# Order of the initial loads in a three-layer attention kernel: stacks ahead of the bulk loads

**Trace summary.** How to read it: one execution, slowest core, us unless ns; L and a number is a source line. 1 busy time by engine, 2 the same in 40 slices (tenths; PEclk the granted TensorE clock), 3 DMA queues, 4 the chain that set the end, 5 groups by cost and what they waited for, 6 DMA issues and landing times.

```text
span 1140.4 us, 26181 instructions
## 1 busy us (share of the span) xinstructions
PE 1031.0 (90%) x10112; PEld 757.9 (66%) x10112; DVE 826.9 (73%) x1889; ACT 696.2 (61%) x1400; POOL 433.0 (38%) x377
## 2 busy tenths in 40 slices
PE   2789999999999999999999999999899999999984
PEld 1577766666777766666677776666677876666642
DVE  2657787677777887777777778777777788777662
ACT  2256666566656576666665666666666667666563
POOL 3114434433324344434333344433423344444322
PEclk8699999999999999999999999999999999999998
DMA  7744242223453422323446233222453442323200
GB/s 146 174 76 67 49 71 44 38 48 67 95 84 76 80 45 45 51 39 63 79 85 112 49 60 64 38 39 48 81 89 77 90 71 39 57 39 56 40 20 19
DMA packets 82370, 74.50 MB, mean 65 GB/s; under 512 B 11668, under 2 KB 82116, under 8 KB 82116
## 3 DMA queue, kind: packets, MB, share of 16 engines
q1 hardware_dynamic: 82248, 72.83, 35.4%
HBM read 17.54 MB, written 4.20 MB: 19 GB/s over the span
## 4 chain that ended last, share of the span: by engine, by line
PE 56%; DVE 22%; DVEq 6%; DMA 4%; ACT 4%; issue 4%; SPq 2%; POOL 1%; ACTq 1%; POOLq 0%
PE pj L539 13%; PE po L696 10%; DVE rowmax L947 9%; PE pj L547 7%; PE mb L648 5%; DVEq L878 5%; PE eb L680 4%; PE pj L706 3%; DMA stack<-len_bias 3%; DVE xn L1013 2%; DVE y L975 2%; ACT probs L811 2%; PE mb L644 2%; DVE stats L983 2%; PE eb L674 2%
## 5 line engine op out<-in xcount | busy, mean ns | idle before, releaser
L811 ACT ACTIVATE probs<-eb 128x512 f32<-128x512 f32 (+1 forms) x768 | 417.4, 563 | 301.1 <-PE eb L680 165.5
L947 DVE TENSOR_REDUCE rowmax<-mb 128x2 f16<-128x512 f32 x512 | 339.6, 693 | 98.6 <-PE mb L648 87.2
L648 PE MATMUL mb<-stack 65*128 65x256 f16 x1024 | 198.6, 275 | 19.9 <-DVE rowmax L947 14.9
L444 POOL TENSOR_TENSOR hl<-qk,hl 128x512 f16<-128x512 f32 x96 | 113.6, 1183 | 235.4 <-ACTq L795 235.2
L680 PE MATMUL eb<-stack 66*128 66x256 f16 x1024 | 196.6, 273 | 5.3 <-DMA stack<-negmax 1.5
L696 PE MATMUL po<-probs,vt 128*32 128x256 f32 x3072 | 193.9, 370 | 1.0 <-ACT probs L811 1.0
L944 DVE TENSOR_REDUCE blockmax<-mb 128x3 f16<-128x384 f32 x256 | 138.5, 556 | 65.5 <-PE mb L645 58.4
L462 POOL TENSOR_TENSOR rstd<-var_eps,minus_half 128x2 f32<-128x2 f32 x64 | 44.8, 700 | 285.0 <-DVE var_eps L988 285.0
L648 PEld LDWEIGHTS mb<-stack 65*128 65x128 f16 x1024 | 87.1, 98 | 86.1 <-DVE rowmax L947 51.0
L696 PEld LDWEIGHTS po<-probs,vt 128*32 128x32 f32 x3072 | 80.9, 110 | 68.6 <-issue 28.4
L680 PEld LDWEIGHTS eb<-stack 66*128 66x128 f16 x1024 | 95.0, 98 | 26.8 <-ACT probs L811 12.5
(11 more groups left out here) (107 smaller groups left out, 1822.5 us busy)
## 6 DMA issues: line engine op xcount, KB each, us to landing
stack<-hl SPq DMA_DIRECT2D x384, 128.0 KB, 4.1
stage<-in_xT SPq DMA_DIRECT2D x16, 256.0 KB, 3.3
x<-in_x SPq DMA_DIRECT2D x16, 256.0 KB, 2.8
stage<-in_ctxT SPq DMA_DIRECT2D x16, 256.0 KB, 3.5
out_y<-xn SPq DMA_DIRECT2D x16, 256.0 KB, 2.2
rows_sb<-in_rows SPq DMA_DIRECT2D x1, 1408.0 KB, 8.3
w_sb<-in_weights SPq DMA_DIRECT2D x1, 1280.0 KB, 11.6
stack<-negmax SPq DMA_DIRECT2D x48, 8.0 KB, 1.8
```

The lines of the kernel that those rows point to most:

```text
L444: pool.tensor_tensor(hl[u % 2][:, side, 1], qk[u % 2][:, side], hl[u % 2][:, side, 0], ALU.subtract).then_inc(lo_ready, 1)
L648: mm = pe.matmul(dst[:, t * SEQ:(t + 1) * SEQ], st[rws, 0, h, t * P:(t + 1) * P], st[rws, 1, h, :], start=True, stop=True)
L811: act.activation(probs[g % 2][:, h % HG, 0:cols_used], eb[n % 2][:, 0:cols_used], ACT.Exp, scale=SCALE).then_inc(probs_ready, 1)
L947: dve.tensor_reduce(most[:, :, h], src[:].rearrange("p (t k) -> p t k", t=ST), AX_X, ALU.max).then_inc(mb_free, 1)
```

**Old kernel.**

| | before |
|---|---|
| median of 3 runs, us | 1142.4 (1141.61 to 1144.14) |
| profiled execution: its own time, us | 1142.74 |
| profiled execution: span, us | 1140.4 |
| TensorE matmul busy, us | 1031.0 (90%) |
| VectorE busy, us | 826.9 (73%) |
| ScalarE busy, us | 696.2 (61%) |
| GpSimd busy, us | 433.0 (38%) |
| granted TensorE clock, mean | 0.978 |

**Reference program.**

```python
# layers 1 and 2 (the first causal, on x; the second on the context)
Q, K, V = (einsum('bsd,hdk->bhsk', src, W) * m for src, W in ((x, Wq), (kv, Wk), (kv, Wv)))
energy  = einsum('bhsk,bhtk->bhst', Q, K)
lengths = sum(energy[:, :, 0, :] != 0, axis=-1)
energy  = where(cols >= lengths, -inf, energy)     # and the causal mask in layer 1
z  = einsum('bhst,bhtk->bhsk', softmax(energy / sqrt(dk)), V) * m
x1 = layernorm(x + z)
# feed-forward block behind layer 2
x3 = layernorm(x2 + (relu(x2 @ fc1.T + b1) * mask0 @ fc2.T + b2) * mask0)
# layer 3: keys with key_value_mask == 0 get -inf
out = layernorm(x3 + attention(x3 @ Wq.T + bq, ctx @ Wk.T + bk, ctx @ Wv.T + bv) @ Wo.T + bo)
```

**Change tried.** The queue's order of transfers changes, two constants and the key mask move from the group of constants to the rest, the rows of ones of stacks 1 and 2 are written by VectorE and GpSimd instead of being copied, the key bias is computed in slot 3 and stored in slot 4, and TensorE's wait for weights and constants is divided among its first steps.

```diff
-        CONSTS = 6
-        REST = 3
+        CONSTS = 4
+        REST = 5
 # SyncE, make_stack(u)
+                if u < STACKS:
+                    sp.wait_ge(rows_set, u + 1)
+                    sp.wait_ge(rows_set_pool, u + 1)
...
                 else:
+                    sp.wait_ge(bias_stored, 16)
                     src = bias_d[batch_of(u)]
 # SyncE, initial loads
             for n in range(FIRST_SPLITS):
                 load_split_weights(n)
             for dst, src in (
-                (headsel[:], headsel_in), (iota[:], iota_in),
-                (ident[:], ident_in), (ident16[:], ident16_in), (causal[:], causal_in), (key_rows_sb[:], key_rows),
+                (headsel[:], headsel_in), (ident16[:], ident16_in), (iota[:], iota_in), (causal[:], causal_in),
             ):
                 sp.dma_start(dst, src).then_inc(const_in, 16)
-            for c in range(GROUP):
+            load_rows(0, 0)
+            stage_in_turn(xT, 1, False)
+            make_stack(0)
+            stage_in_turn(xT, 2, False)
+            for c in range(1, GROUP):
                 load_rows(0, c)
-            stage_in_turn(xT, 1, False)
-
-            sp.wait_ge(bias_done, 1)
-            sp.dma_start(bias_d, key_bias[:]).then_inc(bias_stored, 16)
-            sp.wait_ge(bias_stored, 16)
-
-            sp.wait_ge(rows_set, 2)
-            for n in range(1, STACKS):
-                sp.dma_start(stack[n][MASK_ROW:STACK_ROWS], stack[0][MASK_ROW:STACK_ROWS]).then_inc(rows_copied, 16)
-            sp.wait_ge(rows_copied, 16 * (STACKS - 1))
-            run_slot(0)
+            for dst, src in ((key_rows_sb[:], key_rows), (ident[:], ident_in), (cols_sb[:], cols)):
+                sp.dma_start(dst, src).then_inc(rest_in, 16)
+            make_stack(1)
+            for n in range(FIRST_SPLITS, SPLITS):
+                load_split_weights(n)
+            stage_in_turn(xT, 3, False)
             for dst, src in (
-                (cols_sb[:], cols), (rows_sb[:], rows.unsqueeze(0).broadcast_to([P, NROWS, DIM])),
+                (rows_sb[:], rows.unsqueeze(0).broadcast_to([P, NROWS, DIM])),
                 (w_sb[:], weights.rearrange("w (k p) f -> p w k f", p=P)),
             ):
                 sp.dma_start(dst, src).then_inc(rest_in, 16)
-            for n in range(FIRST_SPLITS, SPLITS):
-                load_split_weights(n)
-            for s in range(1, FILL + ALL):
+            for s in range(2, FILL + ALL):
+                if s == FILL + 1:
+                    sp.wait_ge(bias_done, 1)
+                    sp.dma_start(bias_d, key_bias[:]).then_inc(bias_stored, 16)
                 run_slot(s)
 # GpSimd
-            pool.memset(minus_half[:], -0.5)
             steps["split_x"](0)
             for n in range(1, VTILES):
                 pool.memset(vt[n][:, :, :, DK + 1:VW], 0.0)
+            pool.memset(minus_half[:], -0.5)
+            pool.drain()
+            pool.memset(stack[1][MASK_ROW:STACK_ROWS, 1], 1.0).then_inc(rows_set_pool, 1)
             pool.drain()
             for s in range(FILL + ALL):
+                if s == 1:
+                    pool.drain()
+                    pool.memset(stack[2][MASK_ROW:STACK_ROWS, 1], 1.0).then_inc(rows_set_pool, 1)
+                    pool.drain()
 # TensorE
-            pe.wait_ge(const_in, 16 * CONSTS)
-            pe.wait_ge(w_ready, FIRST_SPLITS)
 # q_a, k_a and v_a of layer 0 wait for w_ready 1, 2 and FIRST_SPLITS, keep_T for the constants
 # VectorE
             dve.wait_ge(const_in, 16 * CONSTS)
-            dve.tensor_scalar(key_bias[:], key_rows_sb[:], 0.0, MASKED, ALU.is_equal, ALU.mult).then_inc(bias_done, 1)
+            dve.memset(stack[1][MASK_ROW:STACK_ROWS, 0], 1.0).then_inc(rows_set, 1)
...
                 if s == FILL:
                     dve.wait_ge(rest_in, 16 * REST)
+                    dve.tensor_scalar(key_bias[:], key_rows_sb[:], 0.0, MASKED, ALU.is_equal,
+                                      ALU.mult).then_inc(bias_done, 1)
...
                 run(steps, s)
+                if s == 0:
+                    dve.memset(stack[2][MASK_ROW:STACK_ROWS, 0], 1.0).then_inc(rows_set, 1)
```

More of the change, by code:

```diff
@@ L263, in build @@
         rows_set = sem("rows_set")
-        rows_copied = sem("rows_copied")
+        rows_set_pool = sem("rows_set_pool")
         bias_done = sem("bias_done")
@@ L502, in _ @@
             steps = steps_of()
-            pool.memset(stack[0][MASK_ROW:STACK_ROWS, 1], 1.0).then_inc(rows_set, 1)
+            pool.memset(stack[0][MASK_ROW:STACK_ROWS, 1], 1.0).then_inc(rows_set_pool, 1)
             pool.drain()
-            pool.memset(minus_half[:], -0.5)
             steps["split_x"](0)
@@ L587, in q_a @@
                         pe.wait_ge(x_split, nth(u))
+                        pe.wait_ge(w_ready, 1)
                     else:
@@ L601, in k_a @@
                         pe.wait_ge(ctxm_ready, nth(u))
+                    elif l == 0:
+                        pe.wait_ge(w_ready, 2)
                     split_features_by_row(bank(u, "k"), (WK1, WK2, WK3)[l], keys_source(u), 0)
@@ L608, in v_a @@
                 def v_a(u):
+                    if layer_of(u) == 0:
+                        pe.wait_ge(w_ready, FIRST_SPLITS)
                     split_rows_by_feature(bank(u, "v"), keys_source(u), (WV1, WV2, WV3)[layer_of(u)], 0)
@@ L624, in keep_T @@
                     pe.wait_ge(keep_ready, nth_counted(u))
+                    pe.wait_ge(const_in, 16 * CONSTS)
                     dst = bank(u, "keep_T")
```

**Predicted.** TensorE was taken to bound the steady state, with the change acting only on the fill; 6.5 us gained by stack 1 minus 3 in slot 2 gives about 3.5 at the third stack, 1142.4 to 1138.9 us, range 1134.0 to 1142.8.

**After the run.** New time over old: 0.9948, so faster.

| | before | after |
|---|---|---|
| median of 5 runs each, us | 1144.02 (1141.61 to 1145.12) | 1137.57 (1134.86 to 1139.87) |
| ratio, 95% interval | | 0.9948 (0.9927 to 0.9968) |
| profiled execution: own time, us | 1142.74 | 1139.87 |
| profiled execution: span, us | 1140.4 | 1137.6 |
| TensorE matmul busy, us | 1031.0 | 1034.0 |

The ratio makes the kernel faster by 0.52%, which is 5.9 us of 1144.02, with an interval from 3.7 to 8.4 us; the two medians are 6.5 us apart. Of the group of constants one (`ident`) and the key mask moved to the rest, which is why 6 became 4. The profiled execution of after happens to be the slowest of its five, so the two traces differ by 2.9 us only.

A forecast was written before the change was run, and what follows sets the result against it.

The forecast's parts named there:

- Stack 0, 5 us: Start of fill: without the queue's two waits, last issue near 18.5 and landing near 23.5 us, a gain of about 5 us.
- push the low part to 13.6 us: GpSimd, stack 0: the new 3.50 us memset of ones stands ahead of the low part, moving its start from 12.52 to about 13.6.
- Stack 1, 6 to 7 us: Fill, second stack: bulk loads now come behind its last transfer, adding about 1.5 us, so it gains 6 to 7 us.
- Slot 2 gives back 3 us: Slot 2: late split weights, and negated maxima meeting the whole weights (landing near 53) in the queue, together cost 3 us.
- The tail on the other side: Late weights and delayed maxima hold slot 2 for 8 us instead of 3; third stack 1.5 us later than before, 1143.9 us.

**Why the prediction was right, and by which terms.**

The main cause: the change takes two waits off the queue ahead of the first stack, the DRAM round trip of the key bias and the copies of the rows of ones. With only these two gone, in the old order of loads and with the rows of ones written by VectorE and GpSimd, the kernel took 1134.17 us against 1144.87 (ratio 0.9912, 0.9891 to 0.9932), and the changed kernel beside it 1136.44. With only the new order and TensorE's divided wait, and both waits kept, it took 1142.27 (0.9977, 0.9955 to 0.9998). In the traces, when the queue issues the negated maxima of the third unit, the end of the fill, the kernel with only the waits gone is 3.8 us ahead of before, the one with only the new order 1.1, and the changed kernel 3.4 and 4.1 in its two traces. So on top of the removed waits the order adds, on the whole, nothing that these runs could measure. A smaller cause lies outside the fill: near 635 us a small write of VectorE took 2.08 us beside a product on GpSimd, in all three traces of kernels without VectorE's new memsets and in none of the five with them. It is worth 2.1 us. Added up, the marks of the traces give 5.5 to 6.2 us as an estimate, and 5.9 were measured.

- **The time.** The prediction said 1138.9 us, 3.5 us below before, with a range from 1134.0 to 1142.8. Measured were 1137.57 us, inside the range, and a gain of 5.9 us (3.7 to 8.4). The direction was right and the size too small. That the time fell inside the range was partly luck: at the third stack, where the forecast added up its 3.5 us, the trace had 1.8, and 1.6 from the clock and 2.1 from VectorE came later, for which the forecast had no term.
- **Stack 0, 5 us.** Measured 5.7 us (28.59 to 22.85). Right: the waits alone gave 4.6 us, the new order alone 2.9. One step on the way failed: GpSimd's new memset was to push the low part to 13.6 us; it started at 11.36. The three earlier memsets of the values' padding end at 7.2 us, since the trace's 1.37 us is the sum of three; 13.6 fits 1.37 us for each. VectorE's write of the length bias was stretched instead, to 2.88 us by GpSimd's next memset, and that did not delay the stack: with this memset held, the write took 0.34 us and the stack still landed at 22.8.
- **Stack 1, 6 to 7 us.** Measured 7.7 us. Right in mechanism: with the bulk loads behind it, its last transfer took 5.6 us to land instead of 6.76, and in the kernel with only the waits gone, where it was issued at the same time behind these loads, 9.90. A part is the clock: the 106 products of slot 1 took 15.17 us before and 13.31 after.
- **Slot 2 gives back 3 us.** This is the term that was mis-sized: between stack 1 and stack 2, 5.9 us were given back (28.6 us against 22.7), so that stack 2 had gained 1.8 us and not 3.5. The mechanism was the one forecast, in both its parts. ScalarE split the late weights first, so that the negated maxima went out 3.7 us behind the start of stack 1 instead of 1.4: 2.3 us, which no run tried by itself. Then the whole weights landed at 53.0, the negated maxima right behind them at 53.2, and the scores waited until 53.28, 8.0 us behind the issue instead of 4.3: 3.7 us. With the bulk loads issued behind the negated maxima this transfer took 1.8 us instead of 7.95, and the stretch 24.1 us instead of 28.6.
- **What made up for it.** The prediction had no term for TensorE's clock. After the third stack the kernel before ran at a granted clock of 0.79 for 8 us where the changed one had 1.00, and one slot later the traces were 3.4 us apart, which is the forecast number by a reason that it had not named. It is no accident of one trace: from the start of the third stack to the issue of that unit's negated maxima it took 23.3 us in all three traces with the old order of loads and 21.7 in all five with the new one.

The tail on the other side, 8 us given back in slot 2, did not come about; 5.9 us is between it and the forecast.

Two things stay open. The medians of the later runs moved by more than the causes above: 8.0 us for the changed kernel and 10.1 us (7.8 to 12.5) with only the waits gone, where the fill and VectorE's write make about 6 us in each. In both traces there is a further step of 1.6 us near 1050 us, where the granted clock was 1.00 and not 0.94 as before; whether an earlier or shorter fill makes such stretches rarer or these were lucky executions was not settled. And whether moving the bulk loads behind the negated maxima makes the changed kernel faster (1134.54 us against 1136.44) lies within the intervals.

**What to carry to other kernels.**

In a fill, look for waits of the issuing queue itself before looking at the order of its loads: a round trip whose result is needed much later held back everything behind it. When bulk loads are moved back in the order, ask which small transfer now comes behind them; here an 8 KB transfer took 7.95 us to land behind loads of 1408 and 1280 KB, and 1.8 us ahead of them. And read a gain at the end of the fill, not at its first milestone: 7.7 us at stack 1 were 1.8 us at stack 2.

**What the runs showed of the hardware.**

- A write of 16x256 elements by VectorE that takes 0.34 us took 2.88 us beside a memset of 2x4096 elements on GpSimd; it ended at 18.76 us, 0.15 us behind the memset's end at 18.61. Held apart, it took 0.34 us. A write of 128x2 elements that takes 0.17 us took 2.08 us beside a product of 128x1024 elements on GpSimd, and TensorE waited 1.97 us for it. The Trainium skill, in "SBUF — State Buffer", section "SBUF: two separate sides", says that VectorE and GpSimd share one port pair that one of them locks for a whole instruction; these rows agree with it. Not every pair collides: at the start both engines wrote ones at the same time, in 3.47 and 3.50 us.
- Two kernels that are the same up to that point ran the same 106 products of slot 1 in 13.31 us at a granted clock of 0.84 and in 11.25 us at 1.00. The engine had waited for a stack before both. This moved the next stack by 2.6 us, which is as much as some of the edits under test.
